# Reordering the start of a two-layer matmul kernel: the load order of x and W, half-sized sums of W blocks, and one rounded-off remainder made by TensorE and ScalarE

### What is the reference?

```python
# x: (32, 128, 2048), w0: (16, 128, 128), W: (2048, 2048), Wr: (8, 2048), A: (8, 16, 2048), B: (8, 2048, 16)
x = x + einsum('bct,bcd->bdt', x, w0[cond])              # layer 0: one 128 x 128 matrix for each batch
base = einsum('btd,od->bto', x, W)                       # layer 1
logits = einsum('btd,ed->bte', x, Wr)
logits = logits + one_hot(lang) * 5.0                    # per batch
topw, topi = top_k(logits, 2)
gates = sum(one_hot(topi) * softmax(topw)[..., None], -2)
h = einsum('btd,erd->bter', x, A)
lora = einsum('bter,bte,eor->bto', h, gates, B)
x = x + base + 2.0 * lora
```

### Which lines change?

x is loaded with the language ids in between, then chunk 3 of W (the second half of T3's block) ahead of chunks 0 and 1, then B, then chunks 4, 6, 2, 7 and 5, with x of batch 2 between them. Chunks 0 and 1 are B11, 2 and 3 T3, 4 and 5 B22, 6 and 7 B21, in both kernels. T1, T2, T4 and T3 are each made in two halves. The low part of piece 4 (tiles 8 and 9, block B21) is no longer made by VectorE: TensorE multiplies the float32 words by a scaled identity, subtracts the high part through a negative identity, and ScalarE copies the sum from the bank. The orders of pairs 0 to 2 on all engines and of the transfers are changed. The repeated part from pair 3 on is as before.

```diff
@@ block.sync
-            load_x(0)
-            sp.wait_ge(ids_in, 16)
+            load_half(0, 0)
+            load_half(0, 1)
+            load_lang()
+            await_ids()
+            load_half(1, 0)
             load_matrix(0)
-            load_x(1)
+            load_half(1, 1)
             load_matrix(1)
-            sp.dma_start(a_words..., aT...).then_inc(a_in, 16)
+            load_a()
+            load_chunk(3)
             load_chunk(0)
             load_chunk(1)
-            sp.dma_start(ids[:, 1, :], lang...).then_inc(lang_in, 16)
+            load_b()
+            load_chunk(4)
+            load_chunk(6)
+            load_matrix(2)
             load_chunk(2)
-            load_chunk(3)
-            sp.dma_start(b_words, bT).then_inc(b_in, 16)
-            for i in range(4, 8):
-                load_chunk(i)
             load_half(2, 0)
-            load_matrix(2)
             load_half(2, 1)
+            load_chunk(7)
+            load_chunk(5)
...
@@ block.tensor
+            def across(n, c, into, before):
+                j, i = divmod(n, 4)
+                pe.wait_ge(diag_w_in, 1)
+                pe.wait_ge(w_high_in, n + 1)
+                if before:
+                    pe.wait_ge(across_in, before)
+                nc.tensor.matmul(into[:], diag_w, words(j)[:, 2 * i + c, :], start=True, stop=False)
+                nc.tensor.matmul(into[:], minus, wall[:, 2 * n + c, 0:NQ], start=False, stop=True
+                                 ).then_inc(across_made, 1)
...
-            product(0, 0, M1, {2: lambda: turn_gated(0, 2, 3)})
-            product(0, 0, M2, {1: lambda: route(1)})
-            product(0, 0, M6, {6: lambda: turn_gated(1, 2, 3)})
-            product(0, 0, M5, {4: lambda: turn_x(2, 2, 3), 5: lambda: spread_x(2)})
-            product(0, 0, M7)
+            product(0, 0, M1, {2: lambda: (across(4, 0, bank_z, 0), across(4, 1, bank_y, 0)), 6: lambda: turn_gated(0, 2, 3)})
+            across_free(2)
+            product(0, 0, M2, {4: lambda: route(1)})
+            product(0, 0, M6, {7: lambda: turn_gated(1, 2, 3)})
+            across_free(1)
+            product(0, 0, M5, {4: lambda: turn_x(2, 2, 3)})
+            product(0, 0, M7, {3: lambda: spread_x(2)})
             turn_x(3, 2, 3)
-            layer0(2, range(0, 2))
+            layer0(2, range(0, 3))
             spread_x(3)
-            product(0, 0, M4, {6: lambda: layer0(2, (2,))})
-            product(0, 0, M3, {2: lambda: layer0(2, (3,))})
+            product(0, 0, M4, {6: lambda: layer0(2, (3,))})
+            product(0, 0, M3)
             layer0(3, range(0, 2))
             route(2)
-            layer0(3, range(2, 4))
-            product(0, 1, M1, {3: lambda: turn_gated(2, 4, 3), 7: lambda: route(3)})
-            product(0, 1, M2, {2: lambda: turn_x(4, 3, 3), 4: lambda: spread_x(4), 6: lambda: turn_gated(3, 5, 3)})
+            product(0, 1, M1, {3: lambda: (layer0(3, (2,)), layer0(3, (3,))), 5: lambda: route(3)})
+            turn_gated(2, 4, 3)
+            product(0, 1, M2, {2: lambda: turn_x(4, 3, 3), 3: lambda: spread_x(4), 5: lambda: turn_gated(3, 5, 3)})
...
@@ block.scalar
+            def across(n, c, source, number):
+                act.wait_ge(across_made, number)
+                nc.scalar.activation(wall[:, 2 * n + c, NQ:2 * NQ], source[:], ACT.Copy).then_inc(across_in, 1)
...
@@ block.vector
-            def make_t1():
-                for i in range(4):
-                    dve.wait_ge(w_in[i], 16)
-                dve.wait_ge(diagonal_in, 1)
-                nc.vector.tensor_tensor(words(T1), words(T3), words(B11), ALU.subtract).then_inc(t_made, 1)
+            def make_t1(h):
+                dve.wait_ge(w_in[CHUNKS.index((B11, h))], 16)
+                dve.wait_ge(w_in[CHUNKS.index((T3, h))], 16)
+                if h == 0:
+                    dve.wait_ge(diagonal_in, 1)
+                nc.vector.tensor_tensor(half_of(T1, h), half_of(T3, h), half_of(B11, h), ALU.subtract
+                                        ).then_inc(t1_made, 1)
...
+                if THROUGH:
+                    nc.vector.tensor_scalar(diag_w, ident[:], w_scale[:, W0:W0 + 1], None, ALU.mult
+                                            ).then_inc(diag_w_in, 1)
...
             low_a1(0, A11)
             scale_a()
+            low_a1(0, A12)
             top_b()
-            low_a1(0, A12)
+            add_diagonal(4)
             diff_b()
-            add_diagonal(4)
             join_w(1, BT, 1)
-            scale_b()
             low_a()
-            make_t1()
+            make_t1(0)
             low_wr()
-            make_t2()
+            scale_b()
+            make_t1(1)
+            make_t2(0)
             low_b(0)
-            make_t4()
             low_b(1)
+            make_t4(0)
+            make_t2(1)
+            make_t4(1)
             top_w()
+            low_b(2)
             join_w(2, W0, 1)
-            low_b(2)
+            low_a21(0)
             scale_w()
-            low_a21(0)
-            pieces(0, 2)
+            find_back(0)
+            make_t3(0)
+            pieces(0, 3)
+            make_t3(1)
+            pieces(3, 1)
+            gates(0)
             make_s3(0)
-            make_t3()
-            pieces(2, 2)
-            gates(0)
-            pieces(4, 1)
+            pieces(5, 1)
             make_s1(0)
...
```

More of the change, by code:

```diff
@@ L217, in cond_resid_kernel @@
         diagonal_in = sem("diagonal_in")
-        t_made = sem("t_made")
+        t1_made = sem("t1_made")
+        t2_made = sem("t2_made")
+        t4_made = sem("t4_made")
         t3_made = sem("t3_made")
@@ L226, in cond_resid_kernel @@
         w_low_in = sem("w_low_in")
+        across_made = sem("across_made")
+        across_in = sem("across_in")
+        diag_w_in = sem("diag_w_in")
         next_bound_in = sem("next_bound_in")
@@ L254, in cond_resid_kernel, with low_done @@
         c22_in = sem("c22_in")
+        THROUGH = (4,)
+        def low_done(engine, n):
+            across = sum(1 for m in THROUGH if m <= n)
+            if n + 1 - across:
+                engine.wait_ge(w_low_in, n + 1 - across)
+            if across:
+                engine.wait_ge(across_in, 2 * across)
         block = ctx.enter_context(nc.Block())
@@ L338, in store22, with load_a, load_lang @@
                 sp.dma_start(out[batches(f, q)[1][1], :, (f + 2) * NQ:(f + 3) * NQ], slot22).then_inc(stored22, 16)
-            sp.dma_start(ids[0:1, 0, :], cond.rearrange("(a b) -> a b", a=1)).then_inc(ids_in, 16)
-            load_x(0)
-            sp.wait_ge(ids_in, 16)
+            def load_a():
+                sp.dma_start(a_words.rearrange("p (k n) -> p k n", n=ER), aT.rearrange("(k p) n -> p k n", p=P)
+                             ).then_inc(a_in, 16)
+            def load_lang():
+                sp.dma_start(ids[:, 1, :], lang.rearrange("(a b) -> a b", a=1).to_broadcast([P, B])
+                             ).then_inc(lang_in, 16)
@@ L358, in _ @@
             load_half(2, 1)
-            spill(0, S1)
-            spill(0, A22)
-            store11(0, 0)
+            load_chunk(7)
+            load_chunk(5)
             load_matrix(3)
+            spill(0, A12)
             load_half(3, 0)
             load_half(3, 1)
+            spill(0, S2)
             spill(0, A11)
-            spill(0, A12)
+            spill(0, S4)
+            spill(0, A22)
             load_half(4, 0)
+            spill(0, S3)
+            store11(0, 0)
             load_half(4, 1)
-            spill(0, S2)
@@ L370, in _ @@
-            spill(0, S4)
+            spill(0, S1)
+            store22(0, 0)
             load_matrix(4)
-            spill(0, S3)
-            spill_gated(0)
             load_matrix(5)
-            store22(0, 0)
             load_half(5, 0)
             store21(0, 0)
-            spill(1, A11)
-            store12(0, 0)
-            load_half(5, 1)
+            load_half(5, 1)
+            spill(1, A22)
+            spill_gated(0)
+            store12(0, 0)
+            spill(1, S2)
+            load_matrix(6)
@@ L381, in _ @@
+            spill(1, A12)
+            spill(1, A11)
+            load_half(6, 0)
+            spill(1, S3)
+            load_half(6, 1)
+            spill(2, A11)
+            store11(0, 1)
+            spill(2, A12)
+            spill(1, S4)
+            load_half(7, 0)
             spill_gated(1)
             spill(1, S1)
[L383 to L389, removed]
@@ L396, in _ @@
             load_matrix(7)
-            spill(2, A11)
-            spill(2, S2)
-            spill(2, S1)
+            load_matrix(8)
+            spill(2, A22)
+            store12(0, 1)
             load_half(8, 0)
             load_half(8, 1)
-            store12(0, 1)
-            spill(2, A22)
+            load_matrix(9)
+            spill(2, S4)
+            spill(2, S2)
             store22(0, 1)
-            load_matrix(8)
-            load_matrix(9)
             store11(0, 2)
             spill_gated(2)
-            spill(3, A11)
+            spill(2, S1)
```

(215 more changed lines are left out.)

102 lines of the change are left out of this document (53 added, 49 removed).

### What does the profiler show before the change?

The page is one execution under the profiler, slowest core; times in us unless marked ns, Lnnn a source line. Parts: engine busy times, 40 slices in busy tenths (PEclk is TensorE's granted clock), DMA queues, the critical chain, the costliest instruction groups (busy, mean ns, idle before and its releaser), DMA issues.

```text
span 1538.7 us, 22725 instructions
## 1 busy us (share of the span) xinstructions
PE 1466.4 (95%) x8904; PEld 763.9 (50%) x8904; DVE 684.3 (44%) x1558; ACT 560.7 (36%) x1013; POOL 106.4 (7%) x161
## 2 busy tenths in 40 slices
PE   3388999999999999999999999999999999999999
PEld 2245555555555565555565544444444444444444
DVE  4996668777876787787777410000000000000000
ACT  5575765556654656564655200000000000000000
POOL 0000000112111111111110000000000000000000
PEclk9699999999999999999999999999999999999999
DMA  9036665556555545564463393443443433443330
GB/s 328 35 105 206 231 210 193 184 166 201 169 177 170 194 153 179 179 200 144 159 201 132 106 368 128 127 127 126 125 124 123 124 125 126 127 126 125 124 122 34
DMA packets 89546, 242.47 MB, mean 158 GB/s; under 512 B 10306, under 2 KB 18242, under 8 KB 89186
## 3 DMA queue, kind: packets, MB, share of 16 engines
q1 hardware_dynamic: 79282, 209.50, 40.5%
q0 software_dynamic: 10160, 31.53, 7.0%
HBM read 135.74 MB, written 105.25 MB: 157 GB/s over the span
## 4 chain that ended last, share of the span: by engine, by line
PE 51%; DMA 1%; DVE 1%; ACT 0%; issue 0%; SPq 0%; ACTq 0%; DVEq 0%
PE bank_x L629 16%; PE bank_z L629 13%; PE raw L629 10%; PE bank_y L629 6%; PE ps_ra L565 1%; PE bank_x L583 1%; PE raw L547 1%; PE bank_z L583 1%; PE bank_y L583 1%; DMA out<-out_sb 1%; PE raw L583 1%; DMA w_spill<-wall 0%; DVE x_ring L1198 0%; DVE comb L1280 0%; DVE wall L1396 0%
## 5 line engine op out<-in xcount | busy, mean ns | idle before, releaser
L629 PE MATMUL bank_x<-wall,comb 128*128 128x512 f16 x2304 | 521.8, 381 | 5.1 <-DVE wall L1369 4.4
L629 PEld LDWEIGHTS bank_x<-wall,comb 128*128 128x128 f16 x2304 | 224.0, 98 | 268.0 <-issue 10.2
L629 PE MATMUL bank_z<-wall,comb 128*128 128x512 f16 x1536 | 343.3, 379 | 1.5 <-DVE comb L1296 1.1
L629 PEld LDWEIGHTS bank_z<-wall,comb 128*128 128x128 f16 x1536 | 149.6, 98 | 179.3 <-DVE comb L1296 1.6
L1355 DVE SCALAR_TENSOR_TENSOR out_sb<-bank_z,back,out_sb 128x512 f32<-128x512 f32 x32 | 24.0, 749 | 428.9 <-PE bank_z L583 428.9
L629 PE MATMUL bank_y<-wall,comb 128*128 128x512 f16 x768 | 174.9, 381 | 0.0
L629 PE MATMUL raw<-wall,comb 128*128 128x512 f16 x768 | 171.0, 379 | 2.1 <-ACT out_sb L912 2.1
L629 PEld LDWEIGHTS raw<-wall,comb 128*128 128x128 f16 x768 | 75.1, 98 | 92.9 <-issue 2.6
L629 PEld LDWEIGHTS bank_y<-wall,comb 128*128 128x128 f16 x768 | 73.2, 98 | 85.7 <-issue 1.7
L565 PE MATMUL ps_ra<-ra_parts,comb 128*128 128x136 f16 x1536 | 101.3, 228 | 12.4 <-DVE comb L1280 6.9
L501 POOL DMA_DIRECT2D w_spill<-wall x112 | 75.8, 679 | 510.2 <-DVE wall L1396 504.0
(11 more groups left out here) (166 smaller groups left out, 1272.1 us busy)
## 6 DMA issues: line engine op xcount, KB each, us to landing
x_spill<-comb SPq DMA_DIRECT2D x105, 512.0 KB, 3.9
comb<-x_spill SPq DMA_DIRECT2D x105, 512.0 KB, 3.4
x_ring<-x SPq DMA_DIRECT2D x64, 512.0 KB, 5.4
out<-out_sb SPq DMA_DIRECT2D x111, 256.0 KB, 4.2
w_spill<-wall POOLq DMA_DIRECT2D x112, 128.0 KB, 2.5
wall<-w_spill SPq DMA_DIRECT2D x7, 2048.0 KB, 10.0
wall<-wT SPq DMA_DIRECT2D x8, 1024.0 KB, 14.6
wall<-wT POOLq DMA_DIRECT2D x8, 1024.0 KB, 6.4
```

The source lines that it names most:

```text
L629: mm = nc.tensor.matmul(into[:], left, tile[:, right * NQ:(right + 1) * NQ], start=(opens and k == 0 and part + right == 0), stop=(k == KH ...
```

### How fast was the old version?

| | |
|---|---|
| time, median of 3 | 1541.46 us |
| profiled execution | 1540.63 us, span 1538.7 us, mean granted TensorE clock 0.983 |
| PE busy over the span | 1466.4 us (95%) |
| DVE busy | 684.3 us (44%) |
| ACT busy | 560.7 us (36%) |
| PE busy from 0 to 200 us | 139.2 us |
| PE busy from 200 to 600 us | 396.5 us |
| DVE busy from 40 to 100 us | 57.4 us |

### What was expected?

TensorE was taken as the bound from about 100 us, fed by VectorE until about 86 us. Gains of 3.5 + 1 + 2 = 6.5 us, less 0.5, took 1541.5 to 1535.5 us, range 1530.5 to 1540.5 us.

### Did it help?

Faster: a run takes 0.77% less time than it did.

The changed kernel takes 1531.38 us (median of 4, 1529.22 to 1532.30) against 1543.12 us for the kernel before on the same chip: 11.7 us less, a ratio of 0.9923, interval 0.9909 to 0.9937. The prediction had 1535.5 us. It started from 1541.46 us, the median of three runs of the kernel before; a fourth run, of 1544.78 us, moved that median to 1543.12 us.

The account below looks back on a forecast made before the run.

Parts of the forecast that it names:

- the across step: Low part of piece 4 moved to TensorE: 1.27 us off VectorE, 0.2 back for the scaled identity, about 2 us of matmuls.
- the start decides: Before about 100 us: only the start can move, and TensorE's gain there passes to the end one for one.
- The start of VectorE: VectorE up to the pieces and last x blocks: reached some 3.5 us earlier, with TensorE following at the second routing.
- the freed piece: Low part of piece 4, taken off VectorE: 1.27 us less work there, 0.2 us given back for the scaled identity.
- two idle times: VectorE ahead of its closed run: 2.25 us for language ids, 2.50 us for B; 3 of 4.75 us expected back.
- The wait of 8.82 us for the gates: TensorE in pair 0: shrinks with the gates asked for at step 6 of M1; added float32 matmuls fall there.
- The sums in halves: Halved sums on VectorE at the start: cost some 0.5 us more in instruction starts.
- The second routing: TensorE, pair 0, step 4 of M2: matmuls run in the 3.41 us wait for the last x block; 1 us gained.
- Pairs 1 and 2: In pair 1, new orders meet TensorE's waits of 3.50 and 2.10 us; 2 us of the 5.6 gained.
- The 0.5 us taken off for collisions of loads: Loads at the start: 0.5 us subtracted from the 6.5 us gain for bounds and x transfers that now collide.
- the feared way to the other side: Chunks 5 and 7 land last, holding T2, T4 and W's bound: 4 us lost, 1543 us; chance of slower 0.08.

### Why was the prediction right about the side and short by half?

**The main cause.** The first 250 us are where TensorE waits for others, and it got through them 10.9 us sooner: M1 of pair 3 was copied out at 240.74 instead of 251.62 us, and 9.9 us of that were left near the end. The kernel takes 1531.38 instead of 1543.12 us (ratio 0.9923, 0.9909 to 0.9937). The 10.9 us are 4.4 us by which VectorE finished the last x block of pair 0 sooner (78.69 instead of 83.09 us), 2.35 us from there to the start of M6 in pair 0, 1.65 us up to M6 of pair 1 and 2.5 us up to pair 3. About 2.4 of the 10.9 us are matmuls that ran at half the clock in the one execution and at the full clock in the other (see below). Timed, the new start alone was worth 1.7 us (1540.74 us, ratio 0.9989, 0.9979 to 0.9998), the new orders and the across step alone 6.6 us (1535.40 us, ratio 0.9957, 0.9940 to 0.9974). So the orders that keep TensorE fed are the greater part. In the trace of the new start alone its lead of 3.3 us was gone at pair 3, to 1.6 us of matmuls of M2 at half the clock, to a longer wait of TensorE (3.46 instead of 2.10 us) that hung on a load of W for the second sweep, and to 1.7 us at half the clock behind the next wait.

**The size of the whole: 6.0 us forecast, 11.7 us measured.** The time itself, 1531.38 us, lies in the range of 1530.5 to 1540.5 us, and that is partly luck: the forecast started from 1541.5 us, and the kernel before came out at 1543.1 us. The measured ratio, taken from 1541.5 us, makes 1529.6 us.

**That the start decides, and a gain there passes to the end: right.** TensorE's busy time from 200 to 600 us is 396.2 us after and 396.5 before, and of the lead of 10.9 us at pair 3, 9.9 us were there at the last pair.

**The start of VectorE, counted together with the freed piece at 3.5 us: right in kind, short by 0.9.** The lead was 4.4 us at the last x block, 3.3 us of it with the new start alone. The prediction ascribed it to two idle times, for the language ids and for B. It missed a third: VectorE stood 4.15 us for A while the scaling of x waited behind that in its queue, and the factors for the x blocks came 4.5 us sooner with part of that scaling ahead of A (19.03 instead of 23.56 us). And B one chunk earlier was not what counted: with the chunks of W and B loaded in the old order the lead at the bound of W fell only from 3.7 to 2.3 us and the time stayed at 1531.59 us.

**The across step, 1 us net within that: not seen in the time.** VectorE came 0.95 us sooner to the last x block with it, but with piece 4 back on VectorE and no across matmuls the kernel took 1530.37 us. Its matmuls took 4.2 us in the trace where 2 us were counted, but they fell into time that TensorE had to wait: without them it stood 3.75 us for the gates. The wait of 8.82 us for the gates, which the prediction expected to shrink with the gates asked for later in M1, shrank to these 3.75 us by the later slot and was filled by the across matmuls.

**The sums in halves, 0.5 us lost in starts: right.** A whole sum took 4.42 us, a half 2.29 us, so each split cost 0.16 us, 0.6 us for four. By the Trainium skill, VectorE: DVE Perf Modes, in the section on the TRN2 errata of SBUF-source operations, a float32 tensor_tensor addition of N elements takes (N + 151) / 0.96 ns, measured as 2291 ns for 2048 elements. The trace agrees: 2.29 us for 2048 elements, and 4.42 us for 4096, where an estimate by the formula gives 4424 ns.

**The second routing, moved from step 1 to step 4 of M2, counted at 1 us: mis-sized.** With 12 instead of 21 matmuls of M2 left behind the wait, 9 fewer at 0.216 us are 1.9 us. The routing behind it ran at the full clock (1.59 us for its 24 matmuls) and not at half (2.85 us). New waits of 0.20 and 0.31 us and a little overlap between groups took 0.8 us of that back, and 2.35 us were left, 1.3 of them by the clock. With the gates and the second routing of pair 0 put back in their old slots M6 started 3.4 us later in the trace and the kernel took 1533.08 us (ratio 0.9934, 0.9918 to 0.9951), an interval that overlaps that of the changed kernel.

**Pairs 1 and 2, counted at 2 us: mis-sized, and half of it on the wrong row.** The traces have 4.1 us there, 1.65 up to M6 of pair 1, of which some 1.1 are the clock, and 2.5 behind it. The wait of 3.50 us for the last x block of pair 1, which the prediction counted on, stayed at 3.01 us. The 2.10 us wait for the next batch's bound went, but one of 1.05 us came ahead of it. What went for good were two later waits of 1.07 us that the sum left out, for an x block at M5 and for the next bound. The stretch from M6 of pair 1 to pair 3 takes 94.19 us in every trace with the new orders, and 96.67, 96.86 and 98.35 us with the old ones (1.68 us of the last at half the clock). With the orders of pairs 1 and 2 alone put back the kernel took 1532.20 us (ratio 0.9931, 0.9914 to 0.9948), 0.8 us more than with them by the medians and 1.2 us by the ratios. The half widths of the two intervals, 0.0017 and 0.0014, make some 3.4 us together (the root of the sum of their squares, 0.0022, times 1543), so the timed runs allow the 2.5 us and allow none.

**The 0.5 us taken off for collisions of loads: no loss beyond the lead of VectorE.** ScalarE did wait 4.30 us for a chunk of T3's block that now comes behind B and two other chunks, and 1.05 us for the last chunk. VectorE waited 1.18 us for the same chunk; this is already inside its 4.4 us. So the feared way to the other side, late chunks that hold the sums and the bound of W, did not come about: the bound of W came 3.66 us sooner. (The 1543 us named for that way are not 4 us lost and 1 us of the across step on top of 1535.5 us, which make 1540.5 us; they need the whole 3.5 us of the start gone as well.)

In sum the prediction's 6 us fell short by 0.9 us at VectorE, 1.35 at the routing, 2.1 in the later pairs and the 0.5 taken off for collisions; that makes the 10.9 us seen at pair 3.

What stays open: how much of the 1.65 us between M6 of pair 0 and M6 of pair 1, and of the 2.35 us before it, is there in the mean of many executions. In the two profiled ones the clock made 1.1 and 1.3 us of them, and whether the new orders bring the full clock more often or these executions met it by chance, no run shows.

### What carries over to other kernels?

When one engine is full and another waits for it, look not only at what the full engine does but at how much work the waiting engine has kept for the time after the wait: nine matmuls moved ahead of it here were 1.9 us less behind it in the trace. Look also at whether the orders behind an early lead can use it: here the new start alone brought 1.7 us, and 4 to 5 us on top of the new orders (1535.40 against 1531.38 us, or by the ratios 0.9957 against 0.9923). The intervals are wide, some 1.5 us to either side for the first and 3.4 us for the second, so that the two differ is not shown by the times. In an in-order queue, look for the operation that waits for data which nothing behind it needs, as the bound of A did ahead of the scaling of x.

### What did the runs show of the hardware?

TensorE's clock falls after some waits and not after others that look the same. Two of the kernels run here have the same orders from M6 of pair 0 on (one makes piece 4 on VectorE, the other has the gates and the second routing of pair 0 in their old slots). Both wait 3.01 us for the last x block of pair 1. Behind that wait the 24 routing matmuls took 2.90 us in the first (half the clock, 1.2 GHz) and 1.59 us in the second (2.4 GHz). The changed kernel had 1.77 us there, and then 3.66 us for nine matmuls that take 2.11 at the full clock. Of the two other kernels with these orders, which have another order of loads or the old start, one took 2.82 and one 2.90 us for the 24 matmuls behind the same wait of 3.01 us. Six of the eight profiles also have a granted clock of 0.83 in one 10 us stretch near 465 us, the kernel before at 470 to 480, and two have none.

The times go with the clock: with the orders of pairs 1 and 2 put back, three executions took 1529.5 to 1530.0 us at a mean granted clock of 0.987 to 0.989, and three took 1534.4 to 1535.6 us at 0.982 to 0.986. So effects of 1 to 2 us need many runs, and one trace can mislead by as much. The Trainium skill says in TensorE: Matmul & The Clock Gate, Part 1, that the same kernel shows a different number of slow matmuls at its start from run to run. Whether one kernel's start here does so no trace shows, as each kernel has one; behind the wait of 3.01 us above, kernels with the same orders differ in the same way.
